# Attention stage: three of four column differences formed by TensorE; dense stage: order of the second norm's work on VectorE and GpSimd

**Trace summary.** One profiled execution on the slowest core, in us unless ns is written; L12 is line 12 of the kernel. 1 busy time (PEld: TensorE's weight loads), 2 busy tenths in 40 slices (PEclk: granted clock), 3 DMA queues, 4 the chain that ended last, 5 costly groups with the idle time before them and its releaser, 6 DMA issues. The chain is left out here.

```text
span 3844.5 us, 65867 instructions
## 1 busy us (share of the span) xinstructions
PE 3095.0 (81%) x14210; PEld 2219.5 (58%) x14210; DVE 3150.5 (82%) x9459; ACT 2430.8 (63%) x6300; POOL 3036.2 (79%) x3463
## 2 busy tenths in 40 slices
PE   3999999999999999999998598888998000377777
PEld 2666666666666666666665477777777000244444
DVE  5999998999999999989997688888888555677776
ACT  3888888888898888888887355555555333111110
POOL 4999999999999999989996566666665577677777
PEclk8999999999999999999999777788877555678788
DMA  4776776677777767766775455555555588677775
GB/s 124 254 255 247 259 255 246 250 255 257 253 254 257 254 248 257 256 246 248 256 256 198 123 183 191 191 183 186 187 181 169 186 284 280 244 243 248 249 248 183
DMA packets 243906, 878.81 MB, mean 229 GB/s; under 512 B 51561, under 2 KB 55499, under 8 KB 218712
## 3 DMA queue, kind: packets, MB, share of 16 engines
q1 hardware_dynamic: 177592, 726.01, 52.9%
q0 software_dynamic: 66208, 151.80, 12.8%
HBM read 312.76 MB, written 568.62 MB: 229 GB/s over the span
## 5 line engine op out<-in xcount | busy, mean ns | idle before, releaser
L805 PE MATMUL ps_y<-w_ya,h0t 128*128 128x256 f32 x3136 | 712.9, 380 | 3.9 <-DVE ps_y L567 3.9
L781 PE MATMUL ps_z<-h1t,w 128*128 128x512 f32 x1568 | 708.1, 594 | 0.0
L805 PEld LDWEIGHTS ps_y<-w_ya,h0t 128*128 128x128 f32 x3136 | 582.7, 191 | 76.4 <-DVE ps_y L567 4.1
L710 ACT ACTIVATE n<-x,nb,r 128x256 f32<-128x256 f32 x784 | 406.5, 589 | 179.9 <-DVE nb L542 179.8
L667 POOL TENSOR_TENSOR nd<-xg,beta_b 128x512 f32<-128x512 f32 x392 | 490.4, 1268 | 0.0
L781 PEld LDWEIGHTS ps_z<-h1t,w 128*128 128x128 f32 x1568 | 283.8, 191 | 282.9 <-issue 282.9
L632 POOL TENSOR_TENSOR r<-ve,neg_half 128x4 f32<-128x4 f32 x392 | 401.5, 1024 | 30.7
L731 ACT ACTIVATE nd<-xg,nb,r 128x256 f32<-128x256 f32 x784 | 404.0, 586 | 28.7 <-DVE nb L572 28.7
L1064 POOL DMA_INDIRECT ndg<-nodes,index x197 | 198.0, 1005 | 265.3 <-DVE x1e L1285 181.5
L1757 ACT ACTIVATE ut<-h2ps_t 128x512 f32<-128x512 f32 x100 | 57.2, 596 | 462.4 <-PE h2ps_t L1776 462.2
L561 DVE SCALAR_TENSOR_TENSOR x<-ps_y,ry,nd 128x256 f32<-128x256 f32 x784 | 339.9, 475 | 2.1 <-POOL ry L632 2.1
(11 more groups left out here) (298 smaller groups left out, 7403.8 us busy)
## 6 DMA issues: line engine op xcount, KB each, us to landing
nodes<-nd SPq DMA_DIRECT2D x196, 1024.0 KB, 3.9
xg<-in_x SPq DMA_DIRECT2D x196, 512.0 KB, 6.4
rows<-n SPq DMA_DIRECT2D x196, 512.0 KB, 4.7
out_x<-og SPq DMA_DIRECT2D x196, 512.0 KB, 6.4
partial<-acc SPq DMA_DIRECT2D x49, 544.0 KB
x_slots<-x1e SPq DMA_DIRECT2D x49, 512.0 KB
rows<-n1e SPq DMA_DIRECT2D x49, 512.0 KB, 5.5
h1own<-rows SPq DMA_DIRECT2D x49, 512.0 KB, 5.5
```

What stands on the lines that cost most here:

```text
L710: last = nc.scalar.activation(n1[c][:, t, 0:D], x1[c][:, t, :], ACT.Relu, bias=nb1[c % 2][:, t:t + 1], scale=r1[c % 2][:, t:t + 1])
L781: last = nc.tensor.matmul(ps_z[m][:], w_12[:, k, m * P:(m + 1) * P], h1t[c % 2][:, k, :, :].rearrange("p t n -> p (t n)"), start=k == 0, s ...
L805: last = nc.tensor.matmul(o, h0t[c % 2][:, h * HT + t, k, :], w_sum[:, k, :], start=False, stop=t == HT - 1 and k == K - 1, skip_group_che ...
```

**Timings so far.**

| what | before |
|---|---|
| time, median of 3 (lowest to highest) | 3845.67 us (3844.02 to 3847.59) |
| time of the profiled execution, and its span | 3846.2 us, 3844.5 us |
| busy share of the span: TensorE (PE), weight loads (PEld) | 81%, 58% |
| VectorE (DVE), ScalarE (ACT), GpSimd (POOL) | 82%, 63%, 79% |
| mean granted TensorE clock | 0.878 |

**Task.**

```python
h = relu(layernorm(x))
# layer 0, graph attention (4 heads of 64), src/dst with loops appended
hw = (h @ W).reshape(n, H, C)
e = leaky_relu(al_src[src] + al_dst[dst], 0.2)      # al_* = einsum(hw, a_*)
ee = exp(e - segment_max(e, dst)[dst])
alpha = ee / (segment_sum(ee, dst)[dst] + 1e-16)
y = segment_sum(hw[src] * alpha[:, :, None], dst).reshape(n, H * C) + bias_gat + h @ W_res + b_res
x = x + gamma * layernorm(y) + beta
# layer 1, two graph convolutions, then PReLU
h = relu(layernorm(x))
z = gcn_conv(gcn_conv(h, W1, b1), W2, b2)
x = x + where(z >= 0, z, prelu_a * z)
```

**Patch.** In the attention stage, the first three columns of each block get their transposed difference from two accumulating fp32 matmuls, one of the source row with the identity and one of the destination row with the negated identity; VectorE subtracts the fourth column alone. TensorE itself waits for the gathers, and GpSimd's next gathers wait for TensorE's transposes where they waited for the difference. VectorE's two small steps of the second norm's scale (`rxd`, `nbx`) move ahead of the denominators. In the dense stage, VectorE takes the moments of `x1` right behind `x1`, ahead of `og` and `zt`; GpSimd raises the `x1` variance to its power ahead of the beta add, and its tag transfers go from the head to the end of a step.

```diff
--- before.py
+++ after.py
@@ -103,6 +103,7 @@
         tag_own = sb(top, "tag_own", [P, C + 1, 2])
         tag_src = sb(top, "tag_src", [P, C, 2])
         before = sb(top, "before", [P, P])
+        neg_ident = sb(top, "neg_ident", [P, P])
 
 
         with ExitStack() as st, nc.Block() as block:
@@ -534,6 +535,15 @@
 
             @block.vector
             def _(dve):
+                def x1_tiles(g, c, h):
+                    dve.wait_ge(yg_ready, 2 * g + h + 1)
+                    for t in range(HT):
+                        u = h * HT + t
+                        last = nc.vector.scalar_tensor_tensor(x1[c][:, u, :], ps_y[h][:, t * D:(t + 1) * D],
+                                                              ry[c % 2][:, u:u + 1], nd[c][:, u, 1, :],
+                                                              ALU.mult, ALU.add)
+                    last.then_inc(x1_half[h], 1)
+
                 def step(i, b):
                     if runs(i, 4, G):
                         g, c = i - 4, (b - 4) % U
@@ -548,29 +558,32 @@
                             y = ps_y[h][:].rearrange("p (t d) -> p t d", t=HT)
                             nc.vector.tensor_tensor(y, y, gamma_d[:].unsqueeze(1).broadcast_to([P, HT, D]), ALU.mult
                                                     ).then_inc(yg_ready, 1)
-                    if runs(i, 3, G):
-                        g, c = i - 3, (b - 3) % U
                         dve.wait_ge(ry_ready, g + 1)
                         dve.wait_ge(xb_ready, g + 1)
                         after(dve, og_half[1], g - U + 1)
                         after(dve, n1_ready, g - U + 1)
-                        for h in range(2):
-                            dve.wait_ge(yg_ready, 2 * g + h + 1)
-                            for t in range(HT):
-                                u = h * HT + t
-                                last = nc.vector.scalar_tensor_tensor(x1[c][:, u, :], ps_y[h][:, t * D:(t + 1) * D],
-                                                                      ry[c % 2][:, u:u + 1], nd[c][:, u, 1, :],
-                                                                      ALU.mult, ALU.add)
-                            last.then_inc(x1_half[h], 1)
-                            if h == 0:
-                                dve.wait_ge(x1_half[0], g + 1)
-                                nc.vector.tensor_copy(bank_tiles(0), bias_tiles).then_inc(seeded[0], 1)
+                        x1_tiles(g, c, 0)
+                        dve.wait_ge(x1_half[0], g + 1)
+                        nc.vector.tensor_copy(bank_tiles(0), bias_tiles).then_inc(seeded[0], 1)
                     if runs(i, 1, G):
                         g, c = i - 1, (b - 1) % U
                         dve.wait_ge(r0_ready, g + 1)
                         after(dve, n0_ready, g - 1)
                         nc.vector.scalar_tensor_tensor(nb0[c % 2][:], mv0[c % 2][:, :, 0], -1.0, r0[c % 2][:],
                                                        ALU.mult, ALU.mult).then_inc(nb0_ready, 1)
+                    if runs(i, 3, G):
+                        g, c = i - 3, (b - 3) % U
+                        x1_tiles(g, c, 1)
+                        dve.wait_ge(x1_half[1], g + 1)
+                        after(dve, x1_moments, g)
+                        for t in range(T):
+                            nc.vector.bn_stats(bs1[:, t, :], x1[c][:, t, :]).then_inc(x1_stats, 1)
+                        dve.wait_ge(x1_stats, (g + 1) * T)
+                        after(dve, nb1_ready, g - 1)
+                        nc.vector.memset(held[:, 0:1], 0.0)
+                        for t in range(T):
+                            last = nc.vector.bn_aggr(mv1[c % 2][:, t, :], bs1[:, t, :])
+                        last.then_inc(x1_moments, 1)
                     if runs(i, 6, G):
                         g, c = i - 6, (b - 6) % U
                         if not isinstance(g, int) or g >= U:
@@ -580,12 +593,6 @@
                             nc.vector.tensor_tensor(og[c][:, h * HT:(h + 1) * HT, :],
                                                     ps_o[h][:].rearrange("p (t d) -> p t d", t=HT),
                                                     x1[c][:, h * HT:(h + 1) * HT, :], ALU.add).then_inc(og_half[h], 1)
-                    if runs(i, 3, G):
-                        g, c = i - 3, (b - 3) % U
-                        dve.wait_ge(x1_half[1], g + 1)
-                        after(dve, x1_moments, g)
-                        for t in range(T):
-                            nc.vector.bn_stats(bs1[:, t, :], x1[c][:, t, :]).then_inc(x1_stats, 1)
                     if runs(i, 5, G):
                         g, c = i - 5, (b - 5) % U
                         after(dve, o_ready, 2 * (g - 1))
@@ -594,14 +601,6 @@
                             nc.vector.scalar_tensor_tensor(zt[c % 2][:, m, :, :].rearrange("p t n -> p (t n)"), ps_z[m][:],
                                                            a_col[:, m:m + 1], zs[:, m, :, :].rearrange("p t n -> p (t n)"),
                                                            ALU.mult, ALU.add).then_inc(zt_ready, 1)
-                    if runs(i, 3, G):
-                        g, c = i - 3, (b - 3) % U
-                        dve.wait_ge(x1_stats, (g + 1) * T)
-                        after(dve, nb1_ready, g - 1)
-                        nc.vector.memset(held[:, 0:1], 0.0)
-                        for t in range(T):
-                            last = nc.vector.bn_aggr(mv1[c % 2][:, t, :], bs1[:, t, :])
-                        last.then_inc(x1_moments, 1)
                     if runs(i, 0, G):
                         dve.wait_ge(x_loaded[b], (b_count(i, b, 0) + 1) * 16)
                         after(dve, x_moments, i)
@@ -649,7 +648,6 @@
                                                      ).then_inc(tag_got, 16)
 
                 def step(i, b):
-                    tag_step(i)
                     if runs(i, 5, G):
                         g, c = i - 5, (b - 5) % U
                         for m in range(K):
@@ -658,6 +656,12 @@
                             passed(pool)
                             nc.gpsimd.tensor_scalar(zs[:, m, :, :], zp[c % 2][:, m, :, :], am_col[:, m:m + 1],
                                                     abz_col[:, m:m + 1], ALU.mult, ALU.add).then_inc(zs_ready, 1)
+                    if runs(i, 3, G):
+                        g, c = i - 3, (b - 3) % U
+                        pool.wait_ge(x1_moments, g + 1)
+                        after(pool, n1_ready, g - 1)
+                        after(pool, r1_ready, g)
+                        inv_sd(r1[c % 2][:], mv1[c % 2][:, :, 1], i, 0, r1_ready, eps)
                     if runs(i, 0, G):
                         pool.wait_ge(x_loaded[b], (b_count(i, b, 0) + 1) * 16)
                         after(pool, x1_half[1], i - U + 1)
@@ -668,12 +672,6 @@
                                                            xg[b][:, h * HT:(h + 1) * HT, :],
                                                            beta_b[:].unsqueeze(1).broadcast_to([P, HT, D]), ALU.add)
                         last.then_inc(xb_ready, 1)
-                    if runs(i, 3, G):
-                        g, c = i - 3, (b - 3) % U
-                        pool.wait_ge(x1_moments, g + 1)
-                        after(pool, n1_ready, g - 1)
-                        after(pool, r1_ready, g)
-                        inv_sd(r1[c % 2][:], mv1[c % 2][:, :, 1], i, 0, r1_ready, eps)
                     if runs(i, 2, G):
                         g, c = i - 2, (b - 2) % U
                         pool.wait_ge(ssq_ready, 2 * g + 2)
@@ -685,6 +683,7 @@
                         after(pool, n0_ready, i - 1)
                         after(pool, r0_ready, i)
                         inv_sd(r0[b % 2][:], mv0[b % 2][:, :, 1], i, 2, r0_ready, eps)
+                    tag_step(i)
 
                 for i in range(G + LAG):
                     step(i, i % U)
@@ -857,6 +856,7 @@
                         ins.then_inc(m_step, 1)
                         dve.wait_ge(m_step, steps[0])
 
+                    nc.vector.tensor_scalar(neg_ident[:], ident[:], -1.0, None, ALU.mult)
                     nc.vector.memset(pair[:, C:CX, :], 1.0)
                     done(nc.vector.tensor_copy(wb_split[:, 0, :], wb[:]))
                     done(nc.vector.tensor_tensor(wb_rest[:], wb[:], wb_split[:, 0, :], ALU.subtract))
@@ -1012,6 +1012,7 @@
                         "yn xg x1 x1stats x1moments vx rx rxd nbx n1 init fixgot fixzero fixstep fixturn fixexp fixcopied"
                         ).split()]
                 LAGE = 6
+                ON_PE = 3
 
                 def by_head(ap):
                     return ap.rearrange("p (h c) -> p h c", h=H)
@@ -1069,7 +1070,7 @@
                         q = b % 2
                         if runs(i, 0, S + 1):
                             after(pool, x1_ready, i - U + 1)
-                            after(pool, diff_ready, i - 1)
```

(36 more changed lines are left out.)

**Effect.** The edit saved 3.2% of the run time.

The changed kernel takes 3721.57 us (median; 3717.11 to 3730.18) against 3845.2 us beside it: ratio 0.968, 95% interval 0.966 to 0.9701. That is 124 us less.

The account below looks back on a forecast made before the run. GpSimd was taken to bound the dense stage, and VectorE and a slowed TensorE in turns the attention stage. 0 there, then -55/2, -43 and +20 us make about -50 us: 3795 us, range 3740 to 3862.

Parts of the forecast that it names:

- The dense stage counts 0: Dense stage: GpSimd's queue sets the 10.33 us period of each of 196 groups, so the change gains 0 us there.
- VectorE's relief: Attention stage: 0.9 us subtraction and 0.3 us scale work a block off VectorE, about 55 us over 49 blocks, halved.
- Half of VectorE's wait for the logits goes: Attention stage: clock falls less often, so half of VectorE's 1.73 us mean wait for logits goes, 43 us saved.
- 20 us for matmuls that stay on the path: Attention stage: twelve fp32 matmuls replace six transposes, about 2 us a block on TensorE; 20 us is added time.
- The strongest way to the other side: Attention stage: clock still falls, added matmuls run at half speed, stage 0.7 us a block longer, 3880 us; no chance given.

**Why the direction was right and the size wrong.**

The main cause of the outcome is TensorE's clock in the attention stage. In the kernel before, TensorE paused up to 2.6 us for ScalarE's copies of the transposed rows; its clock fell to 1.2 GHz behind such pauses, and the granted clock was 0.80 over the stage. With the 18 added instructions a block on TensorE the pause closes and the clock is 1.00. Useless transposes of the same number, added to the kernel before with nothing else, took it from 3843.9 to 3746.9 us, about 97 us of the 124. The Trainium skill, TensorE: Matmul & The Clock Gate, "What's actually happening", puts it as "the default state is throttled, and activity releases the throttle"; the traces agree, with 0.50 and 1.00 in turn behind and between the pauses before, and, in the changed kernel, 1.00 from 2260 to 2800 us and 0.50 from 2900 to 3060 us, where TensorE has no work.

Point by point, each with the step of the prediction first:

- **The dense stage counts 0, because GpSimd's queue sets its period.** The 0 was right. The dense part of the change alone took 3846.0 us against 3843.1 us (ratio 1.0005, interval 0.9996 to 1.0015). GpSimd's work still lay back to back, 10.35 us a group, and the change only swapped two steps in that queue; TensorE's and VectorE's waits moved to other places. That GpSimd is what sets the period is read from these rows; no run took work off GpSimd.
- **VectorE's relief is worth about 28 us: 0.9 us of subtraction and 0.3 us of scale work a block, about 55 us, halved because VectorE is critical in half of the blocks.** The 28 us came out, by luck. With all four columns subtracted on VectorE again, but TensorE's added work kept, the kernel took 3749.7 us against 3721.6: 28 us from the subtraction alone. The subtraction fell by 0.80 us a block (1.21 to 0.41 us), not by 0.9, and the forecast's own 0.9 and 0.3 us make 59 us over 49 blocks, not 55. The scale work gave nothing: with it put back behind the denominators the time was 3721.7 us. And what cut the 0.80 us down to 0.63 us a block (14.84 to 14.21 us) was no alternation of blocks but TensorE, which then bounds the stage (busy 536 of 540 us).
- **Half of VectorE's wait for the logits goes, 43 us.** This is the step that failed. The half had no row behind it, and nearly the whole wait went: over the stage it was 80.3 us before, and 4.2 us in the changed kernel. The useless transposes alone left 3.1 us of it, and of VectorE's wait for ScalarE's `yn` 1.0 of 11.3 us: 87.5 us of waits gone, beside the 96.1 us by which they shortened the 48 blocks (16.91 to 14.91 us a block). The difference of 9 us is not attributed. The forecast took the clock for something that would fall less often. It fell in every second block: a long pause, then a slow node part with late logits, which left TensorE so late itself that its next pause was short, and then a long one again. With the long pause filled, the longest pause was 0.9 us (in the run with all four subtractions) or 1.2 us (with useless transposes), the clock stayed at 1.00 over the 540 us read in each, and so the loss went as a whole.
- **20 us for matmuls that stay on the path.** This failed with it. Clock and added work together were forecast at -43 + 20 = -23 us; the useless transposes, whose own time is in the result, measured -97 us. In that run and in the one with all four subtractions TensorE still waited 22 to 24 of 540 us for the copies, so the added instructions fitted into its idle time. In the whole change they do count: TensorE is then busy 99% of the stage at full clock and sets its 14.21 us a block.
- **The strongest way to the other side: the clock still falls, the added matmuls run at half speed, and the kernel takes 3880 us.** It did not happen: the granted clock with them was 1.00. A clock that falls less often, as the forecast had it, was measured with the added matmuls left out and the rest of the change kept: clock 0.89, 3766.1 us. The rest shortens the pause, but only the added work closed it far enough.

What stays open: how much shorter the filling could be for the clock still to hold. With useless transposes pauses reached 1.2 us without a fall. In the kernel that transposes three columns without subtracting, the clock held behind a pause of 1.77 us and fell behind others of 1.42 and 1.23 us, so the length of one pause does not settle it, and what does is not shown.

**What to carry to other kernels.**

Where a trace shows a matmul taking about twice its time in some blocks, look for the pause ahead of it and for the granted clock in small steps around it; price the whole wait that the slow stretch causes downstream (here 80.3 us of VectorE's), since closing the pause may remove nearly all of it. TensorE's work that lies in its own pause can have a negative price, so moving work from a busy engine into that pause can pay twice, here about 97 and 28 us. Before such a move is built, useless transposes put into the pause show in one run what the clock is worth, less what the filling itself costs.

**What the hardware showed that was not expected.**

A kernel became 2.5% faster by doing strictly more: 18 useless transposes a block, no other edit, 3843.9 to 3746.9 us. The pause that cost the clock was short, 2.54 us in a block of about 17 us, and TensorE was busy for 90% of that stage (483.56 of 540 us), so neither the busy share nor the length of the pause looked like much. The Trainium skill, TensorE: Matmul & The Clock Gate, "Loop structure matters more than you think", marks a copy of the result out of PSUM as one that "doesn't break PE warmth", in a loop whose next matmuls follow immediately. Here they did not follow: the next transposes waited for the copy, since ScalarE had it queued behind its messages, and it was behind this very wait that the clock fell.
